# Epsilon as a third triple of bn_aggr in a LayerNorm between two layers on eight cores

## The chip, the cores and the metric

The kernel runs on all eight cores of one Trainium2 chip. Each core takes 8 of the 64 batch rows, 256 tokens, and no core waits for another. The metric is the time on the device of the slowest core, in microseconds (us).

## The reference

Two layers are applied to `x` of 64 x 32 tokens with 128 features. The first is an adapter with a LayerNorm, its weights picked by a language id per batch row:

```python
h = relu(einsum('bsh,bha->bsa', x, W1[lang]) + b1[lang])
y = x + einsum('bsa,bah->bsh', h, W2[lang]) + b2[lang]
mean, var = mean(y), mean((y - mean)**2)          # over the 128 features
x = x + (y - mean) * rsqrt(var + 1e-5) * gamma[lang] + beta[lang]
```

The second is a mixture of eight experts and a shared one, each `(silu(x Wg) * (x Wu)) Wd` with F = 512, weighted per batch row, and added to `x`.

## The kernel before

A core holds its tokens as 256 columns of `x_in` (features on the partitions). One program per engine is written by hand, in order, with semaphores between them.

**Loads.** SyncE (SP) issues all loads with no wait: `small_in` first (x, W1 and the small inputs), then W2, then the expert weights (`gu_raw`, `dn_raw`).

**Layer 0.** TensorE (PE) runs warm-up matmuls, the hidden layer, and then the two token halves `y_ps[0]` and `y_ps[1]` (tokens on the partitions, 128 x 128 each, line 469). VectorE (DVE) takes `bn_stats` of each half out of PSUM (line 340). One `bn_stats` leaves six values for a token: two triples of count, mean and count times variance. `bn_aggr` merges them into `moments`, mean and variance, one instruction for each half (line 343). DVE then waits for its own two `bn_aggr` (line 344) and adds epsilon to both variances at once into `var_eps` (line 345, the instruction that the change removes). GpSimd (POOL) has only this left to do: it waits for `s_var` and raises `var_eps` to the power -0.5, which gives `rstd` (line 242).

Meanwhile ScalarE (ACT) copies the gamma of each token out of PSUM to `gamma_tok` (line 284), and DVE, in its own order after line 345, forms `centered` = (y - mean) * gamma for each half (line 349, reads PSUM and `gamma_tok`). After `rstd`, DVE makes the first diagonal matrix (line 353), `diag[0]` = identity * rstd, and ACT makes the second (line 289), after its `weight_high(1, 1)` (line 264). PE multiplies `centered` by `diag` (line 490), which scales, transposes and adds to what already lies in `x2T_ps`. Ahead of line 490 PE runs `busy(8)`, eight bf16 matmuls of no use to the result that keep it busy (line 436), and four more behind. ACT and DVE copy the two halves to `x2T` (lines 291 and 393), and PE starts the experts with `gate(0)` (line 504).

**Layer 1.** From there PE runs gate, up and down matmuls of 18 half experts (lines 494 to 496, 504, 515, 541), each fp32 operand split into a high and a low part. ACT does SiLU (line 260) and the high parts, DVE the products (line 369) and the low parts. The last `down_ps` plus `x2T` is stored.

**The starts of the engines.** DVE's first instructions convert a row number that POOL's iota made (lines 316 and 318); it then waits for `small_in` (line 321).

Of the kernel before, what the change touches and what calls it, by code (L numbers as in the profile page):

```python
# [9 lines left out]
ALU = mybir.AluOpType  # L10
ACT = mybir.ActivationFunctionType

P = 128
QUAD = 32
LN_EPS = 1e-5
# [4 lines left out]
def adapter_moe(nc, small, w2, tables, gate_up, down, outT):  # L20
# [6 lines left out]

    D, N = outT.shape
    L, _, _ = tables.shape
    EX, _, F = down.shape  # L30
    E = EX - 1
    KA = w2.shape[1]
# [4 lines left out]
    TT = N // P  # L37
# [18 lines left out]
    with ctx:  # L56
        def sb(name, shape, dt=F32):
            return ctx.enter_context(nc.sbuf_tensor(name, shape, dt))
# [4 lines left out]
        def sem(name):  # L63
            return ctx.enter_context(nc.semaphore(name))
# [19 lines left out]
        neg_half = sb("neg_half", [P, TT])  # L84
# [1 line left out]

        hid = sb("hid", [P, KA, N])
        gamma_tok = sb("gamma_tok", [P, TT, D])
        stats = sb("stats", [P, TT, 6])
        moments = sb("moments", [P, TT, 2])  # L90
        var_eps = sb("var_eps", [P, TT])
        rstd = sb("rstd", [P, TT])
        centered = sb("centered", [P, TT, D])
        diag = sb("diag", [P, TT, P])
# [24 lines left out]
        y_ps = [up_ps[1], gate_ps[2]]  # L119
# [28 lines left out]
        s_y = sem("s_y")  # L148
        s_stats = sem("s_stats")
        s_moments = sem("s_moments")  # L150
        s_var = sem("s_var")
        s_rstd = sem("s_rstd")
        s_centered = sem("s_centered")
        s_diag = sem("s_diag")
# [48 lines left out]
        @block.sync  # L203
        def _(sp):
            sp.dma_start(small_in[:, :], small).then_inc(s_small, 16)
            sp.dma_start(w2_in[:, :, :], w2).then_inc(s_w2, 16)

            def load_gate_up(e):
                sp.dma_start(gu_raw[:, e, :, :], gate_up[e]).then_inc(s_gu[e], 16)

            def load_down(e):
                sp.dma_start(dn_raw[:, e, :], down[e]).then_inc(s_dn[e], 16)

            load_gate_up(1)
            load_gate_up(0)
            load_down(0)
            for e in range(2, EX):
                load_gate_up(e)
                load_down(e - 1)
            load_down(EX - 1)  # L220

            sp.wait_ge(s_result, 1)
            sp.dma_start(outT, result[:, :]).then_inc(s_store, 16)
            sp.wait_ge(s_store, 16)

        @block.gpsimd
        def _(pool):
            nc.gpsimd.memset(tables_in[:, :, :], 0.0).then_inc(s_zero_tab, 1)
            nc.gpsimd.iota(row_i[:, :], pattern=[[0, 1]], base=0, channel_multiplier=1).then_inc(s_row, 1)
            nc.gpsimd.memset(away[:, :, :], -FAR).then_inc(s_far, 1)  # L230
            pool.wait_ge(s_far, 1)
            kept = away[:, :, :].rearrange("p i c -> p (i c)")[:, 0:LA].rearrange("p (l a) -> p l a", a=A)
            nc.gpsimd.affine_select(out=kept, in_=kept, compare_op=ALU.not_equal, fill=0.0, base=0,
                                    pattern=[[-1, L], [0, A]], channel_multiplier=1).then_inc(s_away, 1)
            nc.gpsimd.memset(ident[:, :], 0.0).then_inc(s_zero, 1)
            pool.wait_ge(s_zero, 1)
            nc.gpsimd.affine_select(out=ident[:, :], in_=ident[:, :], compare_op=ALU.not_equal, fill=1.0, base=0,
                                    pattern=[[-1, P]], channel_multiplier=1).then_inc(s_ident, 1)
            nc.gpsimd.memset(neg_half[:, :], -0.5).then_inc(s_neg_half, 1)
            pool.wait_ge(s_neg_half, 1)  # L240
            pool.wait_ge(s_var, 1)
            nc.gpsimd.tensor_tensor(rstd[:, :], var_eps[:, :], neg_half[:, :], ALU.pow).then_inc(s_rstd, 1)

        @block.scalar
        def _(act):
# [66 lines left out]

        @block.vector
        def _(dve):
            dve.wait_ge(s_row, 1)
            nc.vector.tensor_copy(row_f[:, :], row_i[:, :]).then_inc(s_rows, 1)
            dve.wait_ge(s_rows, 1)
# [19 lines left out]

            for t in range(TT):
                dve.wait_ge(s_y, t + 1)
                nc.vector.bn_stats(stats[:, t, :], y_ps[t][:, 0:D]).then_inc(s_stats, 1)  # L340
            for t in range(TT):
                dve.wait_ge(s_stats, t + 1)
                nc.vector.bn_aggr(moments[:, t, :], stats[:, t, :]).then_inc(s_moments, 1)
            dve.wait_ge(s_moments, TT)
            nc.vector.tensor_scalar(var_eps[:, :], moments[:, :, 1], LN_EPS, None, ALU.add).then_inc(s_var, 1)

            dve.wait_ge(s_gamma, 1)
            for t in range(TT):
# [223 lines left out]
def build_program(shapes, types, out_shape):  # L572
    nc = bass.Bass("TRN2", target_bir_lowering=False)  # L573
    args = [nc.dram_tensor(f"in_{name}", shapes[name], types[name], kind="ExternalInput").ap() for name in INPUTS]
    outT = nc.dram_tensor("outT", out_shape, F32, kind="ExternalOutput").ap()
    adapter_moe(nc, *args, outT)
    return nc
# [43 lines left out]
```

## Time and profile before

| what | value |
|---|---|
| time, median of 3 runs (lowest to highest) | 58.24 us (58.14 to 61.66) |
| the profiled execution's own time | 58.09 us |
| its span, slowest core (core 4) | 56.6 us |
| spans of the eight cores | 55.5 to 56.6 us |
| busy share of the span | PE 92%, DVE 72%, ACT 58%, POOL 5% |

The span runs from the first to the last instruction of a core, and the other 1.5 us of the profiled execution lie around it. A start and an end in the trace can be compared within a core; the ends of matmuls are modelled, and they overlap the start of the next one. The cores differ mostly in the moment at which their first load lands.

### The profile page before, as it was taken

How to read it: one execution, taken by the hardware profiler on the slowest of the kernel's cores; microseconds unless marked ns; L12 is line 12 of the kernel's file. 1: busy time of each engine (PE TensorE's matmuls, PEld its weight loads, DVE VectorE, ACT ScalarE, POOL GpSimd, SP SyncE). 2: the span in 40 equal slices, each digit the busy share in tenths (PEclk: the TensorE clock that was granted, in tenths of full speed). 3: DMA queues.
4: the chain of work that ended last, by engine and by line, in shares of the span. 5: the costliest groups of instructions: out<-in, count | busy, mean ns of one | idle time of the engine just before them, and what ended most of it. 6: DMA issues, size and time to landing. Idle time of an engine off the chain costs nothing.

```text
span 56.6 us, 1261 instructions; the slowest of 8 cores (55.5 to 56.6 us)
## 1 busy us (share of the span) xinstructions
PE 52.2 (92%) x367; PEld 47.7 (84%) x367; DVE 40.7 (72%) x87; ACT 32.7 (58%) x64; POOL 2.7 (5%) x12
## 2 busy tenths in 40 slices
PE   2998999999999999999999999999999999999900
PEld 2664799967899999999999999999999999997700
DVE  0204464679548998899899699899699999299130
ACT  0073081645874695675986855987939957734000
POOL 3720000400000000000000000000000000000000
PEclk9999999999999999999999999999999999999999
DMA  0499799998798999999400000000000000000002
GB/s 0 47 294 293 180 327 307 287 356 264 240 214 323 409 361 327 290 367 316 184 29 12 0 0 0 0 0 0 0 0 0 0 0 12 0 6 0 0 0 93
DMA packets 3050, 7.83 MB, mean 138 GB/s; under 512 B 346, under 2 KB 612, under 8 KB 3044
## 3 DMA queue, kind: packets, MB, share of 16 engines
q1 hardware_dynamic: 3024, 7.74, 45.7%
q8 instruction: 3, 0.05, 0.3%
q14 instruction: 3, 0.02, 0.1%
q10 hardware_dynamic: 20, 0.01, 0.1%
HBM read 7.62 MB, written 0.13 MB: 137 GB/s over the span
## 4 chain that ended last, share of the span: by engine, by line
PE 86%; DMA 7%; issue 1%; DVE 1%; DVEq 0%
PE down_ps L541 14%; PE gate_ps L494 7%; PE gate_ps L495 7%; PE gate_ps L496 7%; DMA small_in<-in_small 7%; PE up_ps L494 6%; PE up_ps L496 6%; PE up_ps L495 6%; PE down_ps L494 4%; PE down_ps L496 4%; PE down_ps L495 4%; PE gate_ps L504 3%; PE gate_ps L443 3%; PE up_ps L515 3%; PE gate_ps L436 2%; PE gate_ps L469 1%
## 5 line engine op out<-in xcount | busy, mean ns | idle before, releaser
L260 ACT ACTIVATE silu<-gate_ps 128x512 f32<-128x512 f32 x18 | 10.8, 598 | 9.0 <-PE gate_ps L496 8.6
L369 DVE TENSOR_TENSOR h<-up_ps,silu 128x512 f32<-128x512 f32 (+1 forms) x18 | 12.1, 673 | 4.5 <-ACT silu L260 2.9
L365 DVE TENSOR_TENSOR gu_lo<-gu_raw,gu_hi 128x512 fp32r<-128x512 f32 x16 | 10.9, 686 | 0.0
L494 PE MATMUL gate_ps<-x2T_hi,gu_hi 128*128 128x256 f32 x32 | 10.7, 334 | 0.0
L264 ACT ACTIVATE gu_hi<-gu_raw 128x512 fp32r<-128x512 f32 x16 | 9.8, 622 | 0.0
L541 PE MATMUL down_ps<-h,dn_raw 128*128 128x256 f32 x36 | 9.2, 379 | 0.0
L495 PE MATMUL gate_ps<-x2T_hi,gu_lo 128*128 128x256 f32 x32 | 9.0, 280 | 0.0
L496 PE MATMUL gate_ps<-x2T_lo,gu_hi 128*128 128x256 f32 x32 | 8.9, 279 | 0.0
L496 PE MATMUL up_ps<-xs_lo,gu_hi 128*128 128x256 f32 x31 | 8.7, 281 | 0.0
L494 PE MATMUL up_ps<-xs_hi,gu_hi 128*128 128x256 f32 x31 | 8.7, 281 | 0.0
L495 PE MATMUL up_ps<-xs_hi,gu_lo 128*128 128x256 f32 x31 | 8.7, 279 | 0.0
L541 PEld LDWEIGHTS down_ps<-h,dn_raw 128*128 128x128 f32 x36 | 6.2, 190 | 0.5
L495 PEld LDWEIGHTS gate_ps<-x2T_hi,gu_lo 128*128 128x128 f32 x32 | 6.1, 190 | 0.2
L494 PEld LDWEIGHTS gate_ps<-x2T_hi,gu_hi 128*128 128x128 f32 x32 | 6.1, 189 | 0.2
L436 PE MATMUL gate_ps<-const-bfloat16-1.0 128*128 128x256 bf16 x28 | 5.2, 354 | 1.1 <-PEq L573 1.1
L388 DVE TENSOR_TENSOR h_lo<-h,h_hi 128x512 fp32r<-128x512 f32 x9 | 6.1, 683 | 0.0
L280 ACT ACTIVATE h_hi<-h 128x512 fp32r<-128x512 f32 x9 | 5.6, 623 | 0.9 <-DVE h L369 0.9
L496 PEld LDWEIGHTS gate_ps<-x2T_lo,gu_hi 128*128 128x128 f32 x32 | 6.1, 189 | 0.0
L496 PEld LDWEIGHTS up_ps<-xs_lo,gu_hi 128*128 128x128 f32 x31 | 5.8, 188 | 0.0
L494 PEld LDWEIGHTS up_ps<-xs_hi,gu_hi 128*128 128x128 f32 x31 | 5.8, 188 | 0.0
L495 PEld LDWEIGHTS up_ps<-xs_hi,gu_lo 128*128 128x128 f32 x31 | 5.8, 188 | 0.0
L494 PE MATMUL down_ps<-h_hi,dn_hi 128*128 128x256 f32 x18 | 5.2, 290 | 0.0
(92 smaller groups left out, 77.5 us busy)
## 6 DMA issues: line engine op xcount, KB each, us to landing
gu_raw<-in_gate_up SPq DMA_DIRECT2D x9, 512.0 KB, 12.7
dn_raw<-in_down SPq DMA_DIRECT2D x9, 256.0 KB, 14.6
small_in<-in_small SPq DMA_DIRECT2D x1, 329.5 KB, 3.7
w_in<-in_w SPq DMA_DIRECT2D x1, 192.0 KB, 4.0
outT<-result SPq DMA_DIRECT2D x1, 128.0 KB, 1.8
tables_in<-in_tables ACTq DMA_DIRECT2D x1, 10.0 KB
```

Of the source, the lines that this page charges most:

```text
L260: nc.scalar.activation(silu[:, g % NP, :], gate_ps[g % NP][:, :], ACT.Silu).then_inc(s_silu, 1)
L264: nc.scalar.activation(gu_hi[:, e - 1, m, :], gu_raw[:, e, m, :], ACT.Copy).then_inc(s_whi, 1)
L280: nc.scalar.activation(h_hi[:, n % NS, :], h[:, g % NH, :], ACT.Copy).then_inc(s_hhi, 1)
L365: nc.vector.tensor_tensor(gu_lo[:, e - 1, m, :], gu_raw[:, e, m, :], gu_hi[:, e - 1, m, :].bitcast(F32), ALU.subtract).then_inc(s_wlo, 1)
L369: nc.vector.tensor_tensor(h[:, g % NH, cols], up_bank(g, k)[:, cols], silu[:, g % NP, cols], ALU.mult).then_inc(s_h, 1)
L388: nc.vector.tensor_tensor(h_lo[:, n % NS, :], h[:, g % NH, :], h_hi[:, n % NS, :].bitcast(F32), ALU.subtract).then_inc(s_hlo, 1)
L436: nc.tensor.matmul(fill_ps[:, 0:N], filler[:, 0:P], filler, start=True, stop=True)
L443: nc.tensor.matmul(hid_ps[i][:, 0:N], small_in[:, N + i * P:N + (i + 1) * P], x_in, start=True, stop=False)
L494: nc.tensor.matmul(ps, a_hi, b_hi, start=first, stop=False)
L495: nc.tensor.matmul(ps, a_lo, b_hi, start=False, stop=False)
L496: return nc.tensor.matmul(ps, a_hi, b_lo, start=False, stop=last)
L541: mm = nc.tensor.matmul(down_ps[:, 0:N], dn_raw[:, e, d], h[:, g % NH, k * N:(k + 1) * N], start=g == 0 and k == 0, stop=g == G - 1 and k ...
```

## The change

`stats` gets nine columns for each half in place of six. Two memsets at the head of DVE's program write the third triple: count 0, mean 0, and epsilon * 128 as count times variance. `bn_stats` writes columns 0 to 5 as before; `bn_aggr` reads all nine. As it divides the sum by the count of 128, which the third triple doesn't raise, the variance comes out with epsilon in it. The addition, `var_eps` and `s_var` go; POOL waits for both `bn_aggr` and reads the variances in `moments`, at a step of two values.

```diff
-        stats = sb("stats", [P, TT, 6])
+        stats = sb("stats", [P, TT, 9])
-        var_eps = sb("var_eps", [P, TT])
@@ gpsimd
-            pool.wait_ge(s_var, 1)
-            nc.gpsimd.tensor_tensor(rstd[:, :], var_eps[:, :], neg_half[:, :], ALU.pow).then_inc(s_rstd, 1)
+            pool.wait_ge(s_moments, TT)
+            nc.gpsimd.tensor_tensor(rstd[:, :], moments[:, :, 1], neg_half[:, :], ALU.pow).then_inc(s_rstd, 1)
@@ vector
+            nc.vector.memset(stats[:, :, 6:8], 0.0).then_inc(s_third, 1)
+            nc.vector.memset(stats[:, :, 8:9], LN_EPS * D).then_inc(s_third, 1)
             dve.wait_ge(s_row, 1)
@@ vector
-                nc.vector.bn_stats(stats[:, t, :], y_ps[t][:, 0:D]).then_inc(s_stats, 1)
+                nc.vector.bn_stats(stats[:, t, 0:6], y_ps[t][:, 0:D]).then_inc(s_stats, 1)
+            dve.wait_ge(s_third, 2)
             for t in range(TT):
                 dve.wait_ge(s_stats, t + 1)
                 nc.vector.bn_aggr(moments[:, t, :], stats[:, t, :]).then_inc(s_moments, 1)
             dve.wait_ge(s_moments, TT)
-            nc.vector.tensor_scalar(var_eps[:, :], moments[:, :, 1], LN_EPS, None, ALU.add).then_inc(s_var, 1)
```

## Rows read from the trace of the kernel before

**Rows 1.** The page: busy time, and the granted clock over 40 slices

```profile
PE 52.2 (92%) x367; PEld 47.7 (84%) x367; DVE 40.7 (72%) x87; ACT 32.7 (58%) x64; POOL 2.7 (5%) x12
...
PEclk9999999999999999999999999999999999999999
```

**Rows 2.** Stretches of core 4: us, PE, PEld, DVE, ACT, POOL busy, clock, DMA

```profile
12.96:20.00 7.04, 7.04 (x43) 6.52 (x44) 5.52 (x12) 4.75 (x10) 0.00 (x0) 1.00 0.90 294
20.00:30.00 10.00, 10.00 (x77) 9.68 (x77) 9.44 (x19) 7.67 (x16) 0.00 (x0) 1.00 0.77 256
...
40.00:50.00 10.00, 10.00 (x80) 9.79 (x79) 8.29 (x15) 7.19 (x15) 0.00 (x0) 1.00 0.01 2
```

**Rows 3.** Timeline, core 4, from the statistics to rstd: start us, us, engine, line

```profile
9.65 0.37 DVE L343 BATCH_NORM_AGGREGATE moments<-stats 128x2 f32<-128x6 f32 x2
...
9.87 0.38 ACT L284 ACTIVATE gamma_tok<-up_ps 128x256 f32<-128x256 f32 x1 [1.15 <-PE up_ps L477]
...
10.13 0.17 DVE L345 TENSOR_SCALAR var_eps<-moments 128x2 f32<-128x2 f32 x1
10.15 0.62 ACT L264 ACTIVATE gu_hi<-gu_raw 128x512 fp32r<-128x512 f32 x1
...
10.37 0.35 DVE L349 SCALAR_TENSOR_TENSOR centered<-up_ps,moments,gamma_tok 128x128 f32<-128x128 f32 x1
10.40 0.88 PEld L436 LDWEIGHTS gate_ps<-const-bfloat16-1.0 128*128 128x128 bf16 x8
10.45 0.70 POOL L242 TENSOR_TENSOR rstd<-var_eps,neg_half 128x2 f32<-128x2 f32 x1 [7.31 <-DVE var_eps L345]
10.51 1.05 PE L436 MATMUL gate_ps<-const-bfloat16-1.0 128*128 128x256 bf16 x8
```

**Rows 4.** The same timeline, from rstd to the first expert

```profile
11.25 0.40 ACT L289 ACTIVATE diag<-ident,rstd 128x128 f32<-128x128 f32 x1 [0.47 <-POOL rstd L242]
11.26 0.28 DVE L353 TENSOR_SCALAR diag<-ident,rstd 128x128 f32<-128x128 f32 x1 [0.28 <-POOL rstd L242]
...
11.66 0.30 PEld L490 LDWEIGHTS down_ps<-diag,centered 128*128 128x128 f32 x2 [0.38 <-issue]
11.69 0.46 PE L490 MATMUL down_ps<-diag,centered 128*128 128x128 f32 x2
...
12.52 0.29 DVE L393 COPY x2T<-spare_ps 128x128 f32<-128x128 f32 x1 [0.37 <-PE spare_ps L490]
...
12.96 1.96 PE L504 MATMUL gate_ps<-x2T,gu_raw 128*128 128x256 f32 x8
```

**Rows 5.** Groups of DVE instructions, core 4, 8 to 18 us: busy us, mean ns

```profile
L343 DVE BATCH_NORM_AGGREGATE moments<-stats 128x2 f32<-128x6 f32 x2 | 0.3, 173 | 0.0
...
L340 DVE BATCH_NORM_STATS2 stats<-up_ps 128x6 f32<-128x128 f32 x1 | 0.3, 299 | 1.2 <-PE up_ps L469 1.2
...
L345 DVE TENSOR_SCALAR var_eps<-moments 128x2 f32<-128x2 f32 x1 | 0.2, 172 | 0.1
```

**Rows 6.** Timeline of the first 5 us, core 4: POOL's and DVE's starts

```profile
1.05 0.31 POOL L228 MEMSET tables_in<- 128x256 f32 x1 [0.36 <-POOLq L573]
...
1.56 0.15 DVE L316 CAST row_f<-row_i 128x1 f32<-128x1 int32 x1 [1.56 <-POOL row_i L229]
1.82 0.15 DVE L318 TENSOR_SCALAR row_lang<-row_f 128x1 f32<-128x1 f32 x1
...
4.85 0.17 DVE L321 CAST lang_f<-small_in 128x8 f32<-128x8 int32 x1 [2.87 <-DMA small_in<-in_small]
```

**Rows 7.** The timeline of core 5, around rstd and centered

```profile
10.15 0.70 POOL L242 TENSOR_TENSOR rstd<-var_eps,neg_half 128x2 f32<-128x2 f32 x1 [7.01 <-DVE var_eps L345]
10.19 0.35 DVE L349 SCALAR_TENSOR_TENSOR centered<-up_ps,moments,gamma_tok 128x128 f32<-128x128 f32 x1 [0.19 <-ACT gamma_tok L284]
```

**Rows 8.** The timeline of core 1, where gamma_tok comes late

```profile
10.31 0.35 DVE L349 SCALAR_TENSOR_TENSOR centered<-up_ps,moments,gamma_tok 128x128 f32<-128x128 f32 x1 [0.85 <-ACT gamma_tok L284]
...
10.83 0.28 DVE L353 TENSOR_SCALAR diag<-ident,rstd 128x128 f32<-128x128 f32 x1
```

More of the change, by code:

```diff
@@ L150, in adapter_moe @@
         s_moments = sem("s_moments")
-        s_var = sem("s_var")
+        s_third = sem("s_third")
         s_rstd = sem("s_rstd")
```

## The prediction

> **What bounds the kernel now.** I read the page's busy times first: PE is busy 92% of the span, and its clock is granted in full in every slice, which is the 2.4 GHz level [rows 1]. Next the stretches: from 12.96 us, where the experts begin, PE is busy without a gap to 50 us (two full stretches and the first are shown; the one between them reads the same) [rows 2]. So the experts are a solid block of PE work, and whatever makes the block start earlier by d makes the kernel end earlier by d, as long as nothing that feeds it is late. The change touches only what lies ahead of the block, so I read the timeline of that stretch on the slowest core, core 4, instruction by instruction [rows 3, 4]. It shows a chain of one hand-over after another: second `bn_aggr` to `var_eps` to `rstd` on POOL to `diag` to the matmul of line 490 to the copy of line 393 to `gate(0)`. PE's own useful work is done before the eight filler matmuls of line 436, the last weight load of which ends at 10.40 + 0.88 = 11.28 us, while the load of line 490 begins at 11.66 [rows 3, 4]. The idle 0.38 us are what the reader should see: there PE waits for `diag`, which ends on DVE at 11.26 + 0.28 = 11.54, or 0.12 before the load [rows 4]. `rstd` ends at 10.45 + 0.70 = 11.15 and DVE's `diag` begins 0.11 later, so `rstd` is what set it.
>
> **What the change removes.** The second `bn_aggr` ends at 9.65 + 0.37 = 10.02. DVE's wait for its own result takes until 10.13, 0.11 us, and the addition 0.17, until 10.30; POOL begins at 10.45, 0.15 later [rows 3, 5]. After the change POOL waits for `bn_aggr` itself. The hand-over of 0.15 stays: no row shows one from `bn_aggr` to POOL, but the one from `var_eps` is the same two engines. Were it as short as the 0.11 from POOL to DVE, another 0.04 would go; I keep 0.15, and a longer one than this has no row. What goes is 0.11 + 0.17 = 0.28 us. `rstd` would begin at 10.17 and end at 10.87.
>
> **What it adds to the chain.** Each `bn_aggr` reads nine values in place of six. The trace has no such instruction, so I bound it. From below: `bn_stats` reads 128 values in 299 ns where `bn_aggr` reads 6 in 173 [rows 5], so a value costs at most about 126 / 122 = 1.03 ns on this engine and three cost 3 ns, 6 ns for both. Nothing suggests that more input is faster. From above: cost in proportion to the values, 173 * 9 / 6 = 260, 87 ns each and 0.17 us for both. I take 3 ns, since `bn_aggr` of 6 values lasts as long as the addition on 2, 173 against 172 ns [rows 5]: the duration hardly depends on the values at these sizes. The chain then gains 0.28 - 0.01 = 0.27.
>
> The Trainium skill, page "VectorE: DVE Perf Modes", in its section on the TRN2 errata, has DVE instructions pay a fixed cost each and then about one cycle for an element at 0.96 GHz. By that three more values are an estimated 3 ns each, which the slope between the two rows agrees with; a cost in proportion is what it speaks against.
>
> **What it adds elsewhere.** The two memsets stand at the head of DVE's program. POOL's block begins at 1.05, and DVE's first instruction is at 1.56, held by POOL's iota [rows 6]. The nearest rows for a memset of a few values are DVE's one-value operations, 0.15 us; two end near 1.35, inside this idle time. If they were as long as POOL's memset of 256 values, 0.31 each, they would end at 1.67, and lines 316 and 318 would move by about 0.1; behind them DVE sits until 4.85 for `small_in`, 2.87 us of cover [rows 6]. So they cost nothing, and without that cover 0.3 us. The wait for `s_third` has been met for seven microseconds when DVE comes to it. The larger `stats` moves no transfer, and SP's queue is untouched. POOL reads the variances at a step of two in place of one: for two values I take nothing.
>
> **What is late next.** Four things could take the place of the wait. (a) `centered`: `gamma_tok` ends at 9.87 + 0.38 = 10.25, and on the cores where it is what DVE waits for the hand-over is about 0.11, so `centered` begins at 10.36, as before (10.37) [rows 3]. Its line needs 0.26 us a piece from start to start, as core 1 shows with 10.31 to 10.83 for two [rows 8]; DVE is free for `diag` at 10.36 + 0.52 = 10.88. `rstd` allows it at 10.87 + 0.11 = 10.98, 0.28 earlier than 11.26, so DVE's order costs nothing, with 0.1 to spare. (b) ACT's `weight_high` ends at 10.15 + 0.62 = 10.77, before its `diag` [rows 3]. (c) PE's fillers: the last weight load ends at 11.28 and line 490's would now begin at 11.38. Eight fillers take about 0.88 on the array from 10.51, to 11.39, and line 490's matmul moves from 11.69 to 11.41: it just fits [rows 3, 4]. If instead the modelled end of the fillers, 10.51 + 1.05 = 11.56, is the array's own, the matmul can't begin before 11.56, and only 0.13 is gained. (d) The weights: PE's start of `gate(0)` follows the copy of line 393 (12.52 + 0.29 = 12.81) by 0.15 [rows 4], so it is not a load that it waits for, and moving it by 0.27 brings it to 12.69.
>
> The sum: span 56.6 - 0.27 = 56.3; the profiled execution 58.09 - 0.27 = 57.82. The median stood 0.15 above that execution, 58.24 - 0.27 = 57.97 us.
>
> **Rivals.** *Cover ends first, gain 0 to 0.15.* Either the fillers bind as in (c), 58.24 - 0.13 = 58.11, or the slowest core is in the state of core 1, where `gamma_tok` is late and `diag` follows `centered` at 10.83 rather than `rstd` [rows 8]; then nothing is gained, 58.24. For it: one core in eight shows that. Against it: core 4, the slowest, does not, and an idle 0.38 us on PE stands in the trace.
>
> *`bn_aggr` pays for each merge.* Two triples are one merge, three are two. If a merge and not the instruction is what lasts 173 ns, each `bn_aggr` takes 346, the two end 0.35 later, and 0.28 - 0.35 makes the kernel slower by 0.07: 58.31. It decides from 0.14 us more for each `bn_aggr` on. Against it stands the equality of 173 and 172 ns for so different operations [rows 5].
>
> *POOL and DVE exclude each other, slower.* `rstd` now begins at 10.17, before `centered` at 10.36, where it began after it on core 4. If POOL's instruction kept DVE out until its end at 10.87, `diag` would come 0.52 behind that at about 11.40 and not 11.26: slower by 0.14, 58.38. It costs more than the change gives once `centered` begins later than 11.26 - 0.52 = 10.74. Core 5 speaks against it: POOL's 0.70 us begin there at 10.15 and `centered` at 10.19, within them [rows 7]. The Trainium skill, page "SBUF — State Buffer", section "SBUF: two separate sides", does have DVE and GpSimd share one port pair under an exclusive lock, for DVE operations of certain kinds. By that rule, were `centered` such an operation, the time would be that of this rival; core 5's overlap shows that it is not.
>
> *The change does nothing to the chain,* because POOL is released by something later than `bn_aggr`: 58.24. I see nothing for it.
>
> **Chances.** Full gain 0.62; cover ends first 0.20; `bn_aggr` dear 0.07; exclusion 0.03; nothing or a shift that no step names 0.08. The predicted time is the likeliest, 57.97. The range takes in both bounds of `bn_aggr` (57.97 to 58.13) and the cases up to 58.38; the three times of the kernel near each other (58.09, 58.14, 58.24) scatter by 0.15, so below it reaches to 57.97 - 0.15 - 0.15, about 57.65, and above to 58.4. All cases lie within 0.3 us, 0.5%, of the time before. The limit of 2%, about what a measurement of this kernel can tell from no change, is 1.16 us, four times the whole gain. Same 0.95, and 0.02 and 0.03 for faster and slower are left for what the trace doesn't show.
>
> **What would show it.** Right: no line 345; `bn_aggr` near 176 ns; `rstd` about 0.15 after its end; from the end of the second `bn_aggr` to the load of line 490 1.37 us where it was 11.66 - 10.02 = 1.64; PE's idle time there 0.1 and not 0.38; the block of experts as long as before. Wrong: `bn_aggr` over 0.31 us, a gap between `gamma_tok` and `centered` of more than 0.11 while POOL works, line 490 held with `diag` long done, or a gap inside the block of experts.

## The result, and the profile after

| | before | after |
|---|---|---|
| time, median of 6 runs each | 58.22 us | 57.55 us |
| the profiled execution | 58.09 us | 57.02 us |
| span of the slowest core in it | 56.6 us | 55.5 us |

The ratio of the times is 0.9859, with a 95% interval of 0.9822 to 0.9897: faster by 1.4%, about 0.8 us, where 0.27 were forecast. The measured 57.55 lies 0.1 below the range that was given. The medians here and below are over all executions of a kernel, while the ratios and their intervals leave out those in a second, slower state, here with a time over 1.5% above the fastest of the same kernel.

The page after, its busy times and the granted clock, as in [rows 1]:

```profile
PE 51.5 (93%) x367; PEld 47.7 (86%) x367; DVE 40.8 (74%) x88; ACT 32.7 (59%) x64; POOL 2.7 (5%) x12
...
PEclk9999999999999999999999999999999999999999
```

The timeline of core 4 after, from the head of VectorE's (DVE's) program to the first expert (start us, us, engine, line; what the engine waited for). It answers to [rows 3, 4, 6]:

```profile
1.15 0.06 DVE L314 MEMSET stats<- 128x4 f32 x1 [1.15 <-PEq L574]
1.18 0.06 DVE L315 MEMSET stats<- 128x2 f32 x1
...
1.57 0.15 DVE L317 CAST row_f<-row_i 128x1 f32<-128x1 int32 x1 [0.33 <-POOL row_i L228]
...
9.18 0.38 DVE L345 BATCH_NORM_AGGREGATE moments<-stats 128x2 f32<-128x9 f32 x2
...
9.71 0.71 POOL L241 TENSOR_TENSOR rstd<-moments,neg_half 128x2 f32<-128x2 f32 x1 [6.56 <-DVE moments L345]
...
9.90 0.35 DVE L350 SCALAR_TENSOR_TENSOR centered<-up_ps,moments,gamma_tok 128x128 f32<-128x128 f32 x1 [0.34 <-ACT gamma_tok L283]
9.92 0.88 PEld L437 LDWEIGHTS gate_ps<-const-bfloat16-1.0 128*128 128x128 bf16 x8
...
10.52 0.29 DVE L354 TENSOR_SCALAR diag<-ident,rstd 128x128 f32<-128x128 f32 x1
...
10.92 0.30 PEld L491 LDWEIGHTS down_ps<-diag,centered 128*128 128x128 f32 x2
...
12.22 1.97 PE L505 MATMUL gate_ps<-x2T,gu_raw 128*128 128x256 f32 x8
```

The chain is the forecast one. `rstd` begins 9.71 - 9.56 = 0.15 us after the second `bn_aggr` ends, and from that end to the weight load of the diagonal's matmul (line 490 before, 491 after) it is 10.92 - 9.56 = 1.36 us where it was 1.64. Of the 0.38 us in which TensorE (PE) was idle ahead of that load [rows 4], 0.12 are left: its fillers' last load ends at 9.92 + 0.88 = 10.80. Seven cores of the eight show the same; core 3, whose `gamma_tok` came late, doesn't. All of this also happens 0.46 us earlier in absolute terms (9.56 against 10.02 for the end of `bn_aggr`), and no step of the change explains that: on this core the matmuls that read `small_in` began at 4.89 before and 4.67 after, and took 1.89 and 1.63 us. The end of `bn_aggr` lies anywhere from 9.10 to 10.09 on the eight cores before, and from 8.79 to 9.62 after.

The groups of DVE instructions after give the price of the wider `bn_aggr`, to be read beside [rows 5]:

```profile
L345 DVE BATCH_NORM_AGGREGATE moments<-stats 128x2 f32<-128x9 f32 x2 | 0.4, 186 | 0.0
```

186 ns against 173: 13 ns more each, not 3. Only the second one's 13 ns lie on the chain, as it starts 0.19 us after the first in both kernels: from the end of the second `bn_stats` to the end of the second `bn_aggr` it is 0.285 us before and 0.299 after on core 4.

But the gain does not end there. Measure the experts by themselves, from the first gate matmul to the start of DVE's last addition: before, 53.93 - 12.96 = 40.97 us on core 4; after, 52.85 - 12.22 = 40.63. Over all eight cores it is 40.97 to 41.01 before, and 40.61 to 40.64 after. The block, in which not one instruction was changed, is 0.35 us shorter, and that on every core. The chain of waits near the end shows where. Before (start us, us, what):

```profile
51.12 0.27 PE down_ps L494
...
52.01 0.36 PE down_ps L494
...
53.93 0.42 DVE result L428
```

After, the pieces that answer to them:

```profile
50.41 0.12 PE down_ps L495
...
51.13 0.15 PE down_ps L495
...
52.85 0.42 DVE result L429
```

Before, PE waits at two of the last down matmuls, 0.27 and 0.36 us where a piece takes 0.12; after, only the second is a little longer, 0.15. Each opens a group for which the program waits for `h_lo` from DVE (line 527). The timeline before:

```profile
49.60 0.69 DVE L369 TENSOR_TENSOR h<-up_ps,silu 128x512 f32<-128x512 f32 x1 [1.18 <-ACT silu L260]
...
51.18 0.69 DVE L388 TENSOR_TENSOR h_lo<-h,h_hi 128x512 fp32r<-128x512 f32 x1
...
51.98 0.19 PEld L494 LDWEIGHTS down_ps<-h_hi,dn_hi 128*128 128x128 f32 x1 [0.21 <-issue]
```

The `h_lo` ends at 51.18 + 0.69 = 51.87, and PE's load follows 0.11 later; at the other wait the two are 50.89 and 51.00. Both `h_lo` stand behind the product of 49.60 in DVE's order, and the second needs ScalarE's `h_hi` of that product first. The same product after:

```profile
48.51 0.69 DVE L370 TENSOR_TENSOR h<-up_ps,silu 128x512 f32<-128x512 f32 x1 [0.81 <-ACT silu L259]
```

The same product starts 49.60 - 12.96 = 36.64 us into the block before, and 48.51 - 12.22 = 36.29 after, 0.35 earlier. DVE's idle time ahead of it, which the profile puts down to SiLU, falls from 1.18 to 0.81. The records of DVE's waits, which the timeline leaves out, explain it. Before a product DVE waits for `s_silu` (line 375) and then for `s_up` (line 376), 0.07 us apart in 14 of 17 pairs on core 4 (at the first two products it is more, since matmuls are waited for). In this one place of the kernel before:

```profile
L375 DVEq EVENT_SEMAPHORE  x1: 21/21/21, 49.1 to 49.1; - x1
...
L376 DVEq EVENT_SEMAPHORE  x1: 21/21/21, 49.5 to 49.5; - x1
```

By the start times in the trace, to the nanosecond, they are 0.435 us apart, though the matmul that the second waits for was long done: DVE's instruction stream stood still for 0.37 us. It does so twice in an execution. If DVE's recorded instructions (waits among them) are numbered in order of time from 0, it stands for about 0.40 us ahead of number 59 and 0.37 ahead of number 187, 128 later, on all eight cores, and **in the kernel after at the same two numbers**. But there the stream is two instructions longer ahead of them (two memsets and the wait for `s_third` come, the addition goes). Numbers 59 and 187 are now instructions that stand two places earlier in the program: a wait for SiLU, and the wait for `s_down` that precedes the late product's. Behind the second DVE has to wait 1.1 us anyway, and the stop vanishes in that.

### The profile page after: what moved, and what is told of

It reads as the page before. It is cut to its first block, busy times and chain, and to the rows that moved or that the text cites. A ratio compares the mean times of both kernels' runs of the same rounds, so it can differ in the third digit from the quotient of the medians.

```text
span 55.5 us, 1263 instructions; the slowest of 8 cores (54.9 to 55.5 us)
## 1 busy us (share of the span) xinstructions
PE 51.5 (93%) x367; PEld 47.7 (86%) x367; DVE 40.8 (74%) x88; ACT 32.7 (59%) x64; POOL 2.7 (5%) x12
## 4 chain that ended last, share of the span: by engine, by line
PE 93%; DVE 1%; issue 0%; DVEq 0%
PE down_ps L542 14%; PE gate_ps L437 9%; PE gate_ps L495 7%; PE gate_ps L496 7%; PE gate_ps L497 7%; PE up_ps L495 7%; PE up_ps L497 7%; PE up_ps L496 7%; PE down_ps L495 4%; PE down_ps L497 4%; PE down_ps L496 4%; PE gate_ps L505 4%; PE up_ps L516 3%; PE gate_ps L444 3%; PE gate_ps L470 1%; PE up_ps L470 1%
## 5 line engine op out<-in xcount | busy, mean ns | idle before, releaser
L437 PEld LDWEIGHTS gate_ps<-const-bfloat16-1.0 128*128 128x128 bf16 x28 | 3.4, 124 | 2.1 <-issue 1.1
```

The source lines that it names most:

```text
L437: nc.tensor.matmul(fill_ps[:, 0:N], filler[:, 0:P], filler, start=True, stop=True)
```

## The experiments

Theory A: the change gained twice, 0.26 us by its chain and 0.35 us since it moved a stop in DVE's stream, tied to a count of instructions, off a place where it showed. Theory B: the shorter block comes of the change itself, of the earlier start or of its other data. "Chain" is from here the time from the end of the second `bn_aggr` to the start of the diagonal's first matmul (not its load, 0.03 earlier): 1.67 us before, 1.39 after; "block" is as above.

**e1: two more instructions, no change.**

```diff
@@ vector, kernel before
+            for _ in range(2):
+                dve.wait_ge(s_row, 1)
             dve.wait_ge(s_row, 1)
```

> The kernel before, with two more waits on the semaphore of the iota at the head of VectorE's program, met at once; nothing is left out of the computation. In the traces VectorE stops for 0.40 us at one place of its instruction stream, at the 59th and again at the 187th of its recorded instructions, in both kernels: before, the second stop falls between the two waits ahead of the product of a late half expert and delays it, after, two instructions earlier, where VectorE waits for SiLU anyway. Theory A (the stop sits at a count of instructions, and the change gained 0.35 us by shifting the stream by two): the block of experts, from the first gate matmul to the last addition, shrinks from 40.98 to 40.63 us on all cores, the chain from the second bn_aggr to line 490's matmul stays at 1.67 us, and the time falls by 0.35, to about 57.87. Theory B (the block is shorter because of the earlier start or of what the change does to statistics): block 40.98, time 58.22.

57.76 us against 58.12, ratio 0.9928 (0.9904 to 0.9953). Chain 1.67 on seven cores, block 40.61 to 40.63 on all. Core 4, the late product in DVE's timeline:

```profile
49.07 0.69 DVE L371 TENSOR_TENSOR h<-up_ps,silu 128x512 f32<-128x512 f32 x1 [0.81 <-ACT silu L260]
```

The idle 0.81 of the changed kernel, without the change. Two waits that are met at once made the kernel faster by 0.36 us (by the ratio 0.27 to 0.56). Theory B, which had the block at 40.98 here, falls.

**e2: the change without the longer stream.**

```diff
@@ vector, kernel after
-            nc.vector.memset(stats[:, :, 6:8], 0.0).then_inc(s_third, 1)
-            nc.vector.memset(stats[:, :, 8:9], LN_EPS * D).then_inc(s_third, 1)
@@ gpsimd, behind the memset of neg_half
+            nc.gpsimd.memset(stats[:, :, 6:8], 0.0).then_inc(s_third, 1)
+            nc.gpsimd.memset(stats[:, :, 8:9], LN_EPS * D).then_inc(s_third, 1)
```

> The whole change, but GpSimd writes the third triple and not VectorE, so that VectorE's stream has as many instructions as before the change. Theory A: the stop is back at its old place, block 40.98 us, and only the chain's gain is left (1.67 to 1.39 us from the second bn_aggr to line 490's matmul, less 0.02 for the longer bn_aggr): time 58.22 - 0.26 = 57.96. Theory B: block 40.63 and the time of the changed kernel, 57.55.

57.91 against 58.12, ratio 0.9958 (0.9938 to 0.9978). Chain 1.39 to 1.42 on seven cores, block 40.98 to 41.00 on all. Core 4:

```profile
48.45 0.69 DVE L370 TENSOR_TENSOR h<-up_ps,silu 128x512 f32<-128x512 f32 x1 [1.19 <-ACT silu L261]
```

The stop is back, and what remains is 0.2 us (by the ratio 0.13 to 0.36), in which the gain that the prediction had costed lies. This kernel is the change as I had thought of it.

**e3: the changed kernel again,** on the chip of e1 and e2, with no edit.

> The changed kernel as it is, for comparison on the same chip. Both theories: about 57.55, block 40.63, chain 1.39.

57.41 against 58.12, ratio 0.9868 (0.9838 to 0.9897); block 40.61 to 40.63, chain 1.39 or 1.40 on six cores and 1.77 and 2.11 on the two where `gamma_tok` was late. The gain repeats.

**e4 and e6: how fine is the count?** e4 is e1 with one wait; e6 takes one instruction out of the kernel before.

```diff
@@ vector, kernel before (e6)
-            dve.wait_ge(s_ident, 1)
             dve.wait_ge(s_rstd, 1)
```

> The kernel before with one more wait at the head of VectorE's program. Theory A: the stop falls one instruction earlier, ahead of the wait for SiLU and so within idle time: block 40.63, time about 57.87, as with two. Were the stop tied to something coarser than single instructions: block 40.98. Theory B: block 40.98, time 58.22.

> The kernel before without VectorE's wait for the identity ahead of diag (the wait for rstd, which follows it, covers it), so that VectorE's stream is one instruction shorter. Theory A: the stop falls one instruction later, between the second wait ahead of the late product and the product, where nothing hides it: block 40.98 us, chain 1.67, time 58.12, no change. Were any shift of the stream enough to move the stop into idle time: block 40.63 and 57.8.

e4: 57.84 against 58.12, ratio 0.9945 (0.9923 to 0.9966), block 40.61 to 40.63, chain 1.67 on the four cores where `rstd` set it and 1.71 to 2.90 on the others. e6: 57.99 against 58.04, ratio 0.9996 (0.9972 to 1.002), block 40.96 to 41.00. In e6 the two waits are 0.07 apart again, and now the product starts 0.43 us behind the second. So a single instruction decides: ahead of the wait for SiLU the stop costs nothing, behind it all of it. The place behaves as a count, down to one instruction, over streams that differ by -1, 0, +1 and +2.

**e5: both gains, made apart.** e2's GpSimd memsets and e1's two waits.

> The change with the third triple written by GpSimd (as in e2), and two more met waits at the head of VectorE's program (as in e1). Theory A (chain and stop are separate gains and add): chain 1.39, block 40.63 us, time as of the changed kernel, 57.4. A rival that the two memsets on VectorE themselves matter: slower than the changed kernel by 0.1 or more.

57.59 against 58.04, ratio 0.9899 (0.9851 to 0.9946); chain 1.39 or 1.40 on seven cores, block 40.61 to 40.63. It is level with the changed kernel within the intervals. They are too wide to show a difference of 0.1 us by themselves; that the memsets on DVE do nothing but be counted rests on chain and block, which are the changed kernel's. One core of its profiled execution (59.08 us), core 5, is worth a look for what it waited for. Its timeline:

```profile
11.14 0.63 ACT L265 ACTIVATE gu_hi<-gu_raw 128x512 fp32r<-128x512 f32 x1 [3.50 <-DMA gu_raw<-in_gate_up]
11.68 0.36 ACT L285 ACTIVATE gamma_tok<-up_ps 128x256 f32<-128x256 f32 x1
```

The first expert's weights landed late, ScalarE's copy of gamma stands behind their split in its queue, and the chain took 3.54 us. [rows 8] showed a mild case. The same wait for `gu_raw` stands in the kernel after, on core 3. This suggests a version.

**e7 and e8: gamma and diag ahead of the weights.** The first half's high part now stands behind ScalarE's copy of x2T, the second's behind `input_high(1)`; on DVE the first low part stands behind `x2T_lo`.

```diff
@@ scalar, kernel after
-            weight_high(1, 0)
             act.wait_ge(s_gamma_ps, 1)
...
-            weight_high(1, 1)
...
+            weight_high(1, 0)
...
+            weight_high(1, 1)
             silu_of(0)
@@ vector
-            weight_low(1, 0)
...
+            weight_low(1, 0)
             weight_low(1, 1)
@@ sync, e8 only
-            load_gate_up(1)
             load_gate_up(0)
+            load_gate_up(1)
```

> The changed kernel; ScalarE copies gamma and makes its diag before it touches the first expert's weights, whose high parts it makes after the x2T copy and after input_high, and VectorE makes the low part of the first half later too. In cores whose gu_raw[1] lands late the copy of gamma waited behind weight_high, up to 2.9 us from bn_aggr to line 490's matmul in one core of e4 where 1.39 to 1.67 is usual. Theory: 1.39 us from bn_aggr to that matmul on all eight cores, block 40.63, time equal or less by up to 0.2 (57.2 to 57.4). Rival: the split work is now late for gate(2) and the block grows by 0.1 to 0.6 us.

> As e7, with gu_raw[0] loaded ahead of gu_raw[1], since gate(0) is now the first to need weights. If gate(0) waited for gu_raw[0] on some cores in e7, this is faster than e7 by that wait; if not, equal to e7, 57.2 to 57.4. Rival: gu_raw[1] now comes after the x2T copy on some cores and holds ScalarE's x2T_hi behind it, which delays up(0) and the block.

e7: 57.58 against 58.04, ratio 0.9892 (0.9843 to 0.9942). e8: 57.44, ratio 0.9905 (0.9869 to 0.9940). The mechanism is as expected: the chain is 1.39 or 1.40 us on all eight cores in both, the block 40.60 to 40.63. The swap had nothing to win: in both, `gate(0)` starts 1.26 us behind the diagonal's first matmul on every core, as in the kernel after, so it waited for no load. The time is not better than the changed kernel's (0.9859 and 0.9868) by any interval, and both medians lie above the 57.2 to 57.4 that were expected. The slowest core of each profiled execution is the one whose `bn_aggr` ended last (9.74 us on core 5 in e7, 10.03 on core 7 in e8), and what comes ahead of that isn't touched. Nor does a trace tell what held e7's two longest executions, 59.05 and 59.16 us, each with a core at 57.5 us or more. I know of no version that beats the changed kernel beyond the measurement.

The chain in this table is that of the cores where `rstd` sets it.

| kernel | DVE stream | chain, us | block, us | ratio to before |
|---|---|---|---|---|
| before | 0 | 1.67 | 40.98 | 1 |
| e6 | -1 | 1.67 | 40.98 | 0.9996 |
| e4 | +1 | 1.67 | 40.62 | 0.9945 |
| e1 | +2 | 1.67 | 40.62 | 0.9928 |
| e2 | 0 | 1.39 | 40.99 | 0.9958 |
| e5 | +2 | 1.39 | 40.62 | 0.9899 |
| after, e3 | +2 | 1.39 | 40.62 | 0.9859, 0.9868 |

## Why the prediction was wrong, point by point

- **"What goes is 0.11 + 0.17 = 0.28 us"**: right. POOL starts 0.15 us after `bn_aggr`, and the chain is 0.28 shorter on every core where `rstd` sets it.
- **"I take 3 ns"** for three more values in `bn_aggr`: small, it is 13. The prediction let both `bn_aggr` count, and only the second one's 14 ns reach the chain, so the net gain is 0.28 - 0.014, about 0.26, where 0.27 was said. The slope from `bn_stats` and the rule of the Trainium skill (page "VectorE: DVE Perf Modes", its section on the TRN2 errata) gave the same 3 ns, and both were low by 10; the cost in proportion, 87, was far off too.
- **`centered`, ScalarE, the fillers, `gate(0)`**: right. `centered` begins 0.11 after `gamma_tok`, now inside POOL's instruction (9.90 within 9.71 to 10.42), so the two don't exclude each other. The fillers' last load ends 0.12 ahead of line 491's: the margin of 0.1 was there.
- **"So they cost nothing"**, of the memsets, and **"the block of experts as long as before"**: this is the step that failed. The memsets' own time is hidden (0.06 us each, ended by 1.24, against DVE's wait until 1.57). But an instruction is also a place in its engine's stream, and behind these every later instruction of DVE has another number. That was worth 0.35 us, more than what the change was costed at, and e1 gets it with two empty waits. So more than half of the gain was luck: it came of how many instructions the change adds, not of what they do. The 0.08 for "nothing or a shift that no step names" was the chance that covers it.
- **"From 12.96 us [...] PE is busy without a gap to 50 us [rows 2]"**: true, and read up to the wrong point. The pieces of 0.27 and 0.36 us lie at 51 and 52, in the stretch that I left out. With them the question would have been what DVE was late with, and the answer lay in the trace before: two waits, 0.435 us apart where 0.07 is usual.
- **The range** went to 57.65 by run scatter alone. With the 0.35 in it, 57.97 - 0.35 = 57.62 would have been the forecast. Faster by over 2%, within, or slower: within, as given at 0.95.

Is 0.26 + 0.35 = 0.61 us all of it? The ratios say 0.82 and 0.77 (1 - 0.9859 and 1 - 0.9868, times 58.2 and 58.1), and both intervals end at 0.60. The time is that of the slowest of eight cores, and this adds scatter: the mean of all core spans is steadier. Over the executions that enter the ratio it is 55.36 us for e3 (five) and 56.02 for the kernel before on the same chip (eleven), 0.66 apart. For e1, e2 and e5 the same difference is 0.48, 0.34 and 0.50, where chain and block give 0.35, 0.26 and 0.61, so it still scatters by 0.1. So 0.61 is shown by chain and block in the traces, and up to 0.2 more in the medians is not told apart from the scatter in how early a core gets to `bn_aggr`.

## What to carry to other kernels

An instruction added where its engine is idle can be free in time and still not in place: it renumbers all that follows on that engine, and a stop like those of VectorE's stream here moves onto or off the critical instruction. Where a small edit moves the time by some tenths of a microsecond in a stretch that it doesn't touch, compare the stretches core by core, find the first instruction that differs, and repeat the edit as empty instructions. And read the last microseconds of the chain piece by piece: one matmul of 0.27 us in a row of 0.12 is a wait with a cause.

## What the runs showed of the hardware

- VectorE's stream stopped for 0.37 to 0.40 us at two places, 128 recorded instructions apart, on all eight cores, at the same two numbers in the kernels before and after and in e1, e2, e3, e5 and e6 (in e4 both fall into waits and the waits' times don't show them), so the place in the program moved with the count of instructions, one for one. The profile names no cause and puts such a stop down to whatever the next instruction last waited for (SiLU, in the 1.18 us above). It lists transfers of kind "instruction" on queues of their own, so loading of code is the obvious suspect. The traces speak for it in one thing. The last transfer of the instruction queue q14, 8 KB, begins 0.62 to 0.94 us behind number 187 on every core of every run but e4, and moves with the stop: 37.2 us into the block in the kernel before and e2, 37.3 to 37.6 in e6, 35.6 to 36.0 in the kernels with two more instructions, and in e4 too, which places e4's stop with theirs. But it comes behind the stop, so it isn't itself what VectorE waited for. The cause stays open, and no run here tells whether the stop belongs to the engine or to the recording of its instructions. The Trainium skill, page "Runtime: NRT & Kernel Launch", section "Instruction fetch mechanics", has an engine's code streamed in blocks of 256 instructions while it runs, at a cost that is mostly hidden. Here the distance is 128 and the cost was 0.35 us of the kernel's time, and only where work happened to hang on it was it not hidden.
- The first of the two stops cost nothing in the kernels before and after: DVE's product at its place came 0.40 us later before than after (4.20 and 3.80 us into the block), and PE's matmuls of the block were level with the other kernel's until 38 us into it. A stop costs only where the chain of waits runs through it.
- A `bn_aggr` with a third triple of count zero costs 13 ns more than one with two, 186 against 173. Two in a row start 0.19 us apart either way, so the pair costs 14 ns more.
- A memset of two or four values a partition took VectorE 0.06 us, where its casts and additions on one value took 0.15 [rows 6].
